# A gated attention and ternary feed-forward block: scores reduced in pairs, query and key parts cut from PSUM, ternary weights by integer conversion, and new queues

## The diff under test

- Scores are made in pairs: two matmuls fill both banks of `ps_score`, and one VectorE reduction takes both, 32 in place of 64. A pair waits until the one before is reduced.
- ScalarE no longer lifts the q and k products to SBUF. Leading and trailing parts are both cut from the PSUM bank with the bias added, and the scales are chosen so that no scaling is needed. The bank is free when the trailing part is done.
- A ternary piece takes two passes in place of three: a scaling whose output is a 32-bit integer, and one clip from the integer to float16. The passes `whole` are gone.
- The two gates are loaded to one partition, late, and spread to all by one small product; before, each went to 128 partitions ahead of the last context transfer. The columns' transfer now comes second.
- The second norm's refinement has three small operations in place of four.
- The rows of the stacks are ordered by another head order, and every queue has a new order. In it the 60 filler products `warm.2` stand ahead of `op0.3` and wait for the last `take`.

```diff
-Z_SCALE, W_SCALE, Y_SCALE = 16.0, 64.0, 4.0
-QK_SCALE, V_SCALE, M_SCALE = 4.0, 16.0, 16.0
-PSUM_TO_QK = QK_SCALE / (Z_SCALE * W_SCALE)
+Z_SCALE, W_SCALE, Y_SCALE = 2.0, 64.0, 4.0
+QK_SCALE, V_SCALE, M_SCALE = Z_SCALE * W_SCALE, 16.0, 16384.0
 PSUM_TO_V = V_SCALE / (Z_SCALE * W_SCALE)
 PSUM_TO_O = 1.0 / (V_SCALE * W_SCALE)
 EXP_SCALE = HD ** -0.5 / (QK_SCALE * QK_SCALE)
-ROUNDER = 1.5 * 2 ** 23
 SHIFT = 24.0
...
 SP_STEPS = """
-    ctx.0 ctx.1 ctx.2 ctx.3 small.0 ctx.4 w.0 w.1 x.0 w.2 ff.0 w.3 w.4 ff.1 w.5 w.6 w.7 ff.2 rows.0 ff.3 ff.4 ks.0
-    qs.0 ff.5 ff.6 ks.1 ff.7 bo.0 b2.0 store.0 store.1 store.2 store.3
+    ctx.0 cols.0 ctx.1 ctx.2 ctx.3 ctx.4 w.0 x.0 w.1 w.2 gates.0 w.3 w.4 ff.0 ff.1 w.5 ff.2 w.6 w.7 ff.3 ks.0 qs.0
+    rows.0 ff.4 ff.5 ff.6 ff.7 ks.1 bo.0 b2.0 store.0 store.1 store.2 store.3
 """
 PE_STEPS = """
-    warm.0 cx.0 cx.1 warm.1 cx.2 cx.3 k.0 cx.4 cx.5 cx.6 cx.7 k.1 k.2 k.3 k.4 xx.0 xx.1 xx.2 xx.3 k.5 k.6 k.7 q.0 q.1
-    score.0 score.1 q.2 score.2 score.3 q.3 score.4 score.5 k.8 score.6 score.7 k.9 score.8 score.9 k.10 score.10
-    score.11 k.11 score.12 score.13 k.12 score.14 score.15 k.13 score.16 score.17 k.14 score.18 score.19 k.15 score.20
...
-    v.11 expo.36 expo.37 expo.38 pv.8 expo.39 expo.40 expo.41 expo.42 thr.1 expo.43 expo.44 op0.0 op1.0 op0.1 expo.45
-    pv.9 expo.46 expo.47 op1.1 pv.10 op0.2 pv.11 op1.2 op0.3 warm.2 op1.3 yt.0 f1.0 f1.1 f1.2 yt.1 f1.3 f1.4 f1.5 f1.6
-    f2.0 f1.7 f2.1 f2.2 f2.3
+    warm.0 cx.0 cx.1 cx.2 cx.3 warm.1 cx.4 cx.5 cx.6 k.0 cx.7 k.1 k.2 k.3 xx.0 xx.1 xx.2 k.4 k.5 gate.0 xx.3 k.6 k.7
+    q.0 q.1 score.0 q.2 score.1 q.3 score.2 k.8 score.3 k.9 k.10 score.4 k.11 score.5 k.12 score.6 k.13 score.7 k.14
+    score.8 k.15 score.9 v.0 score.10 mr.0 score.11 v.1 score.12 expo.0 expo.1 thr.0 expo.2 score.13 expo.3 v.2 expo.4
...
+    score.31 expo.32 pv.6 thr.1 expo.33 expo.34 expo.35 pv.7 mr.3 expo.36 expo.37 expo.38 pv.8 expo.39 expo.40 expo.41
+    op0.0 expo.42 expo.43 op0.1 pv.9 expo.44 expo.45 op0.2 expo.46 expo.47 op1.0 pv.10 pv.11 warm.2 op0.3 op1.1 op1.2
+    op1.3 yt.0 f1.0 f1.1 f1.2 yt.1 f1.3 f1.4 f1.5 f1.6 f1.7 f2.0 f2.1 f2.2 f2.3
 """
...
+    clip.4 fold.47 acc.40 fold.46 clip.5 o_lo.5 take.6 o_lo.6 take.7 op.0 o_lo.7 st2.0 clip.6 refine2.0 norm2.0 op.1
...
+    clip.7 yt_lo.0 st2.1 clip.8 refine2.1 norm2.1 clip.9 f1_hi.0 yt_lo.1 f1_hi.1 f1_lo.0 f1_lo.1 clip.10 clip.11
...
+    clip.12 clip.13 f1_hi.2 f1_hi.3 f1_lo.2 clip.14 clip.15 f1_hi.4 f1_lo.3 f1_hi.5 f1_hi.6 f1_lo.4 f1_lo.5 f2.0
...
+            if kind in ("q", "k"):
+                by, place = TAKEN_BY[kind + "_lo", i]
+                return step_done[kind + "_lo", by], place + 1
...
+        def qk_part(eng, kind, i):
+            at = FILL_AT[kind[0], i]
+            eng.wait_ge(fill_ready, FILLED_AT[kind[0], i] + 1)
+            part = 0 if kind[2:] == "hi" else 1
+            if kind[0] == "q":
+                return (q_stage[:, part, i, :], ps_fill[:, at % 2, 0:NQ], qk_col[:, i:i + 1], q_stage[:, 0, i, :])
+            c, s = key_unit(i)
+            return (k_stage[:, part, c, half(s)], ps_fill[:, at % 2, 0:KH], qk_col[:, 4 + c:5 + c],
+                    k_stage[:, 0, c, half(s)])
...
+                to, frm, bias, _ = qk_part(eng, kind, i)
+                if by == "act":
+                    done = on.activation(to, frm, ACT.Identity, bias=bias)
+                else:
+                    done = on.tensor_scalar(to, frm, bias, None, ALU.add)
+                done.then_inc(step_done[kind, by], 1)
+                return
...
+                to, frm, bias, hi = qk_part(eng, kind, i)
+                on.scalar_tensor_tensor(to, frm, bias, hi, ALU.add, ALU.subtract).then_inc(step_done[kind, by], 1)
+                return
...
-        def round_waits(eng, i):
-            eng.wait_ge(piece_rounded, i + 1)
+        def round_piece(eng, on, by, i):
+            eng.wait_ge(thr_ready, i // 8 + 1)
+            frm, scale = piece_of(w1_raw if i < 8 else w2_raw, i), inverse[:, i // 8:i // 8 + 1]
+            if by == "act":
+                done = on.activation(frm.bitcast(I32), frm, ACT.Copy, scale=scale)
+            elif by == "dve":
+                done = on.tensor_scalar(frm.bitcast(I32), frm, scale, None, ALU.mult)
+            else:
+                done = on.tensor_scalar(frm.bitcast(I32), frm, scale, 0.0, ALU.mult, ALU.add)
+            done.then_inc(step_done["round", by], 1)
+        def clip_piece(eng, on, by, i):
+            after(eng, "round", i)
             if i >= 8:
-                eng.wait_ge(piece_done, 8)
+                after(eng, "clip", *range(8))
+            first, second = (ALU.max, ALU.min) if by == "dve" else (ALU.min, ALU.max)
+            one = 1.0 if by == "dve" else -1.0
+            on.tensor_scalar(ternary_of(i), piece_of(w1_raw if i < 8 else w2_raw, i).bitcast(I32), -one, one, first, second) \
+                .then_inc(step_done["clip", by], 1)
...
-                elif kind == "small":
-                    for a, b in ((col[:, :], cols), (g_raw[:, 0:1], g_x.partition_broadcast(P)),
-                                 (g_raw[:, 1:2], g_f.partition_broadcast(P))):
-                        sp.dma_start(a, b).then_inc(small_loaded, 16)
+                elif kind == "cols":
+                    sp.dma_start(col[:, :], cols).then_inc(small_loaded, 16)
+                elif kind == "gates":
+                    for n, g in enumerate((g_x, g_f)):
+                        sp.dma_start(g_raw[0:1, n:n + 1], g.partition_broadcast(1)).then_inc(gates_loaded, 16)
...
                         pe.wait_ge(ident16_ready, 1)
+                    if i == 2:
+                        pe.wait_ge(o_taken, 2 * DC)
...
-                    c, t, s, j = i // 16, i // 8 % 2, i // 4 % 2, i % 4
-                    if i % 16 == 0:
+                    c, t, s, pair = i // 8, i // 4 % 2, i // 2 % 2, i % 2
+                    if i % 8 == 0:
                         after(pe, "q_hi", c)
                         after(pe, "k_hi", *(u for u in range(2 * DC) if key_unit(u)[0] == c))
                     if i == 0:
                         pe.wait_ge(z_lifted_x, DC)
                         pe.wait_ge(z_lifted_c, 2 * DC)
-                    if i >= 2:
-                        pe.wait_ge(max_taken, i - 1)
-                    rows = slice(HD * j, HD * (j + 1))
-                    pe.matmul(ps_score[0:HQ, i % 2, 0:KH], q_stage[rows, 0, c, tile(t)], k_stage[rows, 0, c, half(s)],
-                              start=True, stop=True, tile_position=(HD * j, 0)).then_inc(score_ready, 1)
+                    if i:
+                        pe.wait_ge(max_taken, i)
+                    for b in range(2):
+                        j = 2 * pair + b
+                        rows = slice(HD * j, HD * (j + 1))
+                        pe.matmul(ps_score[0:HQ, b, 0:KH], q_stage[rows, 0, c, tile(t)], k_stage[rows, 0, c, half(s)],
+                                  start=True, stop=True, tile_position=(HD * j, 0)).then_inc(score_ready, 1)
...
+                elif kind == "gate":
+                    bank, _, _, _ = fill(kind, i)
+                    pe.wait_ge(ones_ready, 1)
+                    pe.wait_ge(gates_loaded, 32)
+                    pe.matmul(bank[:, 0:2], ones[0:1, :], g_raw[0:1, :], start=True, stop=True).then_inc(fill_ready, 1)
...
-                    act.wait_ge(small_loaded, 48)
-                    on.activation(g_tanh, g_raw, ACT.Tanh).then_inc(tanh_ready, 1)
+                    bank = filled("gate", i)
+                    on.activation(g_tanh, bank[:, 0:2], ACT.Tanh).then_inc(tanh_ready, 1)
...
-                elif kind in ("q", "k"):
-                    bank, n = filled(kind, i), LIFT_AT[kind, i]
-                    if n == 0:
-                        act.wait_ge(z_lifted_c, 2 * DC)
-                    if n >= RING:
-                        after(act, QK_LIFTS[n - RING][0] + "_lo", QK_LIFTS[n - RING][1])
-                    c, wide, done = (i, NQ, q_lifted) if kind == "q" else (4 + key_unit(i)[0], KH, k_lifted)
-                    on.activation(qk_lift[:, n % RING, 0:wide], bank[:, 0:wide], ACT.Identity, bias=qk_col[:, c:c + 1],
-                                  scale=PSUM_TO_QK).then_inc(done, 1)
...
-                elif kind == "whole":
-                    round_waits(act, i)
-                    act.wait_ge(ones_ready, 3)
-                    on.activation(whole_of(i).bitcast(BF16), piece_of(w1_raw if i < 8 else w2_raw, i), ACT.Identity,
-                                  bias=minus_rounder[:, :]).then_inc(step_done["whole", "act"], 1)
+                elif kind == "round":
+                    round_piece(act, on, "act", i)
...
-                    on.tensor_scalar(x_z[:, i, :], x_res[:, i, :], rstd2[0:HQ, 3, i:i + 1], rstd2[0:HQ, 2, i:i + 1],
-                                     ALU.mult, ALU.add).then_inc(y_normed, 1)
+                    on.tensor_scalar(x_z[:, i, :], x_res[:, i, :], mean_var2[:, i, 0:1], rstd2[0:HQ, 3, i:i + 1],
```

(70 more changed lines are left out.)

70 lines of the change are left out of this document (20 added, 50 removed).

## What the kernel has to compute

```python
def quantize(W):                                  # ternary weights
    gamma = jnp.mean(jnp.abs(W))
    return jnp.clip(jnp.round(W / (gamma + 1e-5)), -1.0, 1.0)

# x (8, 224, 512), context (8, 750, 512), 16 heads of 32
q = layer_norm(layernorm(x), gq, betq); c = layer_norm(context, gkv, betkv)
Q, K, V = heads(q @ Wq + bq), heads(c @ Wk + bk), heads(c @ Wv + bv)
attn = softmax(einsum('bhqd,bhkd->bhqk', Q, K) * 32 ** -0.5)
x = x + tanh(g_xattn) * (merge(einsum('bhqk,bhkd->bhqd', attn, V)) @ Wo + bo)
y = layernorm(x)
x = x + tanh(g_ffn) * (relu(y @ quantize(W1).T + b1) @ quantize(W2).T + b2)
# W1 (2048, 512), W2 (512, 2048)
```

## Baseline

| what | value |
|---|---|
| time, median of 2 runs | 162.21 us (161.26 to 163.16) |
| the profiled execution: time, span of its slowest core | 162.2 us, 160.4 us |
| spans of the 8 cores | 154.2 to 160.4 us |
| granted TensorE clock of the 8 cores, of the profiled one | 0.925 to 0.967, 0.926 |
| TensorE busy | 139.5 us, 87% |
| VectorE busy | 117.2 us, 73% |
| ScalarE busy | 97.7 us, 61% |
| GpSimd busy | 78.9 us, 49% |
| VectorE busy from 20 to 40 us | 18.67 us in 46 instructions, TensorE 16.66 us |
| TensorE busy from 110 to 120 us | 6.78 us |
| VectorE's 16 clips (two-byte input) | 8 of 0.488 us, 8 of 0.424 us |
| chain that ended last, by engine | TensorE 59%, VectorE 19%, ScalarE 7%, DMA 7% |
| issue of the column and the two gate transfers, in the chain of waits | 0.43 us each, at 2.53, 3.00 and 3.47 us |
| wait of the last context transfer, in the same chain | 10.46 us, from 4.42 us |
| ScalarE's 12 lifts of the q and k products | 8 of 0.566 us, 4 of 0.446 us |

### Its profile

How to read it: one execution, slowest core, us unless ns; L and a number is a source line. 1 busy time by engine, 2 the same in 40 slices (tenths; PEclk the granted TensorE clock), 3 DMA queues, 4 the chain that set the end, 5 groups by cost and what they waited for, 6 DMA issues and landing times.

```text
span 160.4 us, 3533 instructions; the slowest of 8 cores (154.2 to 160.4 us)
## 1 busy us (share of the span) xinstructions
PE 139.5 (87%) x1320; PEld 102.5 (64%) x1320; DVE 117.2 (73%) x286; ACT 97.7 (61%) x193; POOL 78.9 (49%) x93
## 2 busy tenths in 40 slices
PE   4929678879999989999899999898928979999993
PEld 4919555548445746666575556555407969999992
DVE  1462798989879878286989789999798295995311
ACT  3025568988885385839977987787536079852000
POOL 2042452724760749758985879524699376000000
PEclk9985859999999996599999999999995799999999
DMA  4699999899995459940240000200000200001010
GB/s 126 155 218 282 325 408 246 196 359 267 302 236 129 104 145 313 264 95 4 71 190 0 4 2 0 63 0 0 4 0 0 57 4 2 4 0 33 23 36 29
DMA packets 8101, 18.83 MB, mean 117 GB/s; under 512 B 3066, under 2 KB 5114, under 8 KB 7060
## 3 DMA queue, kind: packets, MB, share of 16 engines
q1 hardware_dynamic: 8084, 18.61, 41.2%
HBM read 15.06 MB, written 0.46 MB: 97 GB/s over the span
## 4 chain that ended last, share of the span: by engine, by line
PE 59%; DVE 19%; ACT 7%; DMA 7%; issue 3%; SPq 2%; POOL 1%; DVEq 0%; ACTq 0%
PE ps_fill L491 27%; PE ps_score L589 8%; DMA work<-ctx_in 7%; PE ps_exp L617 6%; PE ps_fill L688 6%; PE ps_pv L636 4%; PE ps_score L491 3%; PE ps_pv L521 3%; DVE row_max L907 3%; DVE o_norm L927 2%; DVE stats L861 2%; ACT work L785 2%; DVE wk_parts L898 2%; DVE ctx_t L335 2%; POOL rstd L1020 1%
## 5 line engine op out<-in xcount | busy, mean ns | idle before, releaser
L907 DVE TENSOR_REDUCE row_max<-ps_score 112x1 f32<-112x375 f32 x64 | 33.2, 543 | 11.1 <-PE ps_score L589 10.8
L785 ACT ACTIVATE work<-ps_exp 125x448 f32<-125x448 f32 x48 | 23.9, 544 | 10.7 <-PE ps_exp L617 6.2
L365 POOL TENSOR_TENSOR wk_parts<-work 125x224 f32<-125x224 f32 x23 | 17.0, 747 | 15.5 <-ACT work L785 11.6
L491 PE MATMUL ps_fill<-ctx_t,wk_parts 128*128 128x375 f16 x96 | 18.3, 335 | 3.6 <-DVE wk_parts L898 3.2
L1050 POOL TENSOR_SCALAR w_raw<-w_raw,inverse_scale 128x1024 f32<-128x1024 f32 x16 | 19.9, 1252 | 0.0
L491 PE MATMUL ps_fill<-wv_parts,ctx_t 128*125 128x256 f16 x144 | 19.9, 292 | 0.0
L589 PE MATMUL ps_score<-k_stage,q_stage 32*112 32x375 f16 x64 | 17.4, 374 | 1.2 <-DVE row_max L907 0.9
L491 PEld LDWEIGHTS ps_fill<-wv_parts,ctx_t 128*125 128x125 f16 x144 | 16.9, 146 | 1.8 <-issue 1.8
L617 PE MATMUL ps_exp<-q_stack,k_stack 100*128 100x224 f16 x96 | 16.0, 273 | 1.5 <-ACT work L785 0.7
L803 ACT ACTIVATE x_normed<-w_raw 128x1024 f32<-128x1024 f32 x16 | 16.8, 1051 | 0.2
L491 PEld LDWEIGHTS ps_fill<-ctx_t,wk_parts 128*128 128x128 f16 x96 | 8.7, 100 | 10.6 <-issue 6.4
(11 more groups left out here) (125 smaller groups left out, 242.7 us busy)
## 6 DMA issues: line engine op xcount, KB each, us to landing
w_raw<-w1t SPq DMA_DIRECT2D x4, 1024.0 KB, 22.1
w_raw<-w2t SPq DMA_DIRECT2D x4, 1024.0 KB, 9.6
k_stack<-k_stage SPq DMA_DIRECT2D x24, 93.8 KB, 5.3
w_raw<-w_k SPq DMA_DIRECT2D x2, 512.0 KB, 12.6
w_raw<-w_q SPq DMA_DIRECT2D x2, 512.0 KB, 14.5
w_raw<-w_v SPq DMA_DIRECT2D x2, 512.0 KB, 18.9
w_raw<-w_o SPq DMA_DIRECT2D x2, 512.0 KB, 23.5
work<-ctx_in SPq DMA_DIRECT2D x3, 224.0 KB, 3.6
```

Of the source, the lines that this page charges most:

```text
L365: on.tensor_tensor(folds[:, i % PROBS, :], probs[:, i % PROBS, 0:NQ], probs[:, i % PROBS, NQ:2 * NQ], ALU.add).then_inc(step_done["fold", ...
L491: done = pe.matmul(out_ap, left(a, c), right(b, c), start=first and n == 0, stop=last and n == total - 1)
L785: on.activation(probs[:, i % PROBS, :], ps_exp[0:KR, i % 3, 0:2 * NQ], ACT.Exp, scale=EXP_SCALE).then_inc(exp_done, 1)
L907: on.tensor_reduce(row_max[:, c, t, s, j:j + 1], ps_score[0:HQ, i % 2, 0:KH], AX.X, ALU.max) \
```

## Forecast, written ahead of the run

TensorE was taken to bound the kernel where most of the change acts. Start -2.1, middle -3 and seam +1.5 us sum to -3.6 us, giving 158.5 us, range 154.5 to 162.5.

## Measured

Run time went up by 1.9%.

The changed kernel takes 165.32 us (median, 164.38 to 169.85) against 164.19 us of the kernel before in the same comparison; the ratio is 1.0187, 95% interval 1.0126 to 1.0249. It is slower by about 3 us, where 158.5 us were forecast.

What follows compares the result with a forecast made beforehand.

Steps and rivals of the forecast that it cites:

- the gain of 3 us in the middle: From 40 to 110 us and the next 10: half of TensorE's waits, 3.1 and 3.2 us, go, -3 us.
- The seam, forecast +1.5 us: Last o_norm product to first feed-forward product: first tile's norm starts after the fillers, 11.0 us becomes 12.5, +1.5 us.
- keep their length: From 130 us on: TensorE works nearly without gaps, 27.12 of 30.4 us, so the feed-forward products do not change.
- the way to the other side: Before the feed-forward products: TensorE idles near 4 us, clock falls, they lose 3 us, middle gains nothing, 164.5 us total.
- The start, forecast -2.1 us: Before the first score: two gate transfers leave the chain, 0.9 us, and VectorE has three pieces fewer, 1.2 us.
- I count half as gone: Middle: half of TensorE's waits, 3.1 us from 40 to 110 us and 3.2 in the next 10, vanish, -3 us.
- only TensorE's waits can go: Whole kernel: the change removes almost no product, so time can be saved only where TensorE waits; no size of its own.

## Afterwards

### Why the prediction was wrong

**Outcome.** 158.5 us was forecast, 3.6 us below the kernel before. The changed kernel took 1.0187 of the kernel before (1.0126 to 1.0249), about 3 us more. The main cause is the place that the new TensorE queue gives its 60 filler products: ahead of op0.3, the first query tile's last projection product, and waiting for the last o_norm product (the multiplication on VectorE that normalises the last piece of the attention's output). With op0.3 (and op1.1, op1.2, which were ready) moved ahead of the fillers and nothing else touched, the changed kernel took 158.39 us, ratio 0.9715 (0.9589 to 0.9840) to the kernel before. In the forecast itself the step that missed by most is another one, the gain of 3 us in the middle: by the medians of the eight cores the forecast was off by 4.5 us there, by 2.0 at the start, 0.8 in the feed-forward products and 0.3 in the seam.

**The seam, forecast +1.5 us.** From the last o_norm product to the first feed-forward product it is 12.5 us, 10.7 before: the term was right in sign and nearly in size (+1.8). What was missed is how much was at stake and what it did to its neighbours. The fillers took 6.05 us at the low clock, after a wait of 3.4 us in which the clock fell; with products in that wait they took 3.52 us. And they pushed the first tile's norm back, so that TensorE waited 2.51 us for it right before the feed-forward products. With only the two ready products op1.1 and op1.2 ahead of the fillers the seam was 10.4 us and the kernel took 1.0107 of the kernel before (0.9892 to 1.0321); with op0.3 ahead too it was 6.3 us. That length was never in the sum: the seam of the changed kernel swallows 6.2 us that were there to be had.

**The feed-forward products, forecast to "keep their length".** They did not: 28.2 became 28.9 us, because a stretch at granted clock 0.50 fell on their first 3.1 us. That this could happen stood in the prediction as the way to the other side, at 3 us and a total of 164.5 us. It came true with 0.8 us. That 164.5 us lies near what was measured is luck in part: it kept a start gain of 2.1 us that is not there, and a middle that neither gains nor loses, where it lost 1.5. The granted clock was 0.50 from 117.3 to 124.1 us, falling within TensorE's wait of 3.40 us and rising while the fillers ran, and it was 1.00 throughout the seam and the products where the wait was filled and the norm ran beneath the fillers. By the Trainium skill, "TensorE: Matmul & The Clock Gate", section "What's actually happening", the default state is the throttled one and activity releases it. The trace agrees as to the rise, which came at 124.1 us beneath the fillers; which state is the default no run here shows.

**The start, forecast -2.1 us.** On the slowest core the first score came at 34.9 instead of 37.4 us, but the medians of the eight cores are 35.3 and 35.4 us. The forecast took it from one core, whose start was the latest of the eight. The wait for the last context transfer did leave the chain, and the last transposition of the context ended 1.0 us earlier (21.7 against 22.7 us, medians), but the first score did not follow. VectorE's work ahead of it fell by 0.9 us (25.3 to 24.4 us), not 1.2. What holds the first score was not found.

**The middle, forecast -3 us.** From the first score to the last o_norm product it took 82.1 us, 80.6 before. The sizes of the pieces were estimated well: paired maximum 0.936 us (estimate 0.93), clip 0.69 us (estimate 0.8). The step that failed is "I count half as gone", of TensorE's waits, as if less work on ScalarE and GpSimd shortened waits by itself. No wait was named that would end. Of the 6.3 us that were halved, 2.8 are moreover one wait of the seam, op0.3's for its last factor (3.56 us, ending at 120.76 us), and the new order keeps a wait of 3.4 us in its place. A second step, "only TensorE's waits can go", missed too: TensorE's busy time in the middle fell by 4.1 us (75.4 to 71.2, medians), as paired score products overlap more (17.2 to 12.1 us busy) and six projection products now run behind the last o_norm product, against which stands more work at the low clock. Idle time took its place, 5.0 us before and 10.4 after. Of the 10.4 us 3.4 are the seam's wait; the others, on the slowest core, are for row maxima 3.2 us, for the shift 1.5, for the transfer of the constant rows into the key stack, now queued behind 24 others, 1.1, for the shifted query rows 1.0. With them the time at granted clock 0.50 went from 5.1 to 11.7 us in this stage.

At equal low clock the middle comes out at most about 1 us better. On cores that had none in this stage the kernel before took 78.1 and 78.6 us and the changed kernel with one filler in place of 60 took 78.6 us; on cores with 10.2 us of it the kernel before took 82.3 and 82.5 us, the changed kernel 81.5 us, and with op0.3 ahead of the fillers 81.1 to 81.4 us. (The middle of the changed kernel holds six projection products fewer than that of the kernel before, and with op0.3 ahead three more.) So what the middle loses goes with the clock. Reducing the scores singly again in the changed kernel made no difference that can be seen (ratio 1.0197, interval 0.9982 to 1.0412), so no loss or gain by pairing is shown.

**What stays open.** Which of the waits in the middle binds was not tried one by one, nor how the ternary conversion alone, put into the kernel before, would have come out. That the waits cause the extra low clock in the middle is argued from the traces; only at the seam did an edit, op1.1, op1.2 and op0.3 ahead of the fillers, remove it. Nor is the placement costly in every order: in the kernel before, the fillers moved ahead of op0.3 gave 1.0134 (0.9955 to 1.0312), which is not told from noise.

### What to carry to other kernels

Filler products that keep TensorE's clock belong beneath a wait, not ahead of a product that another engine's chain needs: look at which product feeds the next norm or evacuation, put that and all that is ready before the filler, and make the filler's first instruction follow without a gap. This is shown for the changed kernel, whose op0.3 is ready early; in the kernel before, where it is ready late, the fillers' place made no difference that can be told from noise. When passes are taken off engines that are not the bound, count nothing until the wait that they end is named; and take a stage's length from all cores, not from the slowest one. When a change alters several things at once, test the seams of the new order first, for one misplaced run of instructions hid a difference of 4.6% here (0.9715 against 1.0187).
